# Graph attention and expert attention on one core: attention of layer 1 and projections of layer 2 in one stage, one exponential per score

## What was changed

`project` and `largest_sources` go; `attend_and_project` does layer 1's attention, layer 2's two projections and its largest scores in one block. h stays in SBUF. Three blocks of h are normalized during the attention, the other seven during the projections, one ahead of need. Block 0 is transposed before the last head's units. The count table is read again block by block and masked during the projections of the last blocks. A unit now takes, on VectorE, max(level0 + 0.8 s, level1), then one exponential with bias 0.2 s, then the clamp and the count. `attend` serves layer 2 alone, with the same single exponential; its skip bias is added to the shift row once, where before GpSimd added it to every block.

```diff
-                for i, slope in enumerate((1.0, SLOPE)):
-                    last = dve.tensor_scalar(src_col[:, b, :, i], terms[:, b, 0, :], slope, None, ALU.mult)
-                last.then_inc(scores_ready, 1)
+                dve.tensor_tensor(src_col[:, b, :, :], terms[:, b, 0, :].unsqueeze(2).broadcast_to([P, HEADS, 3]),
+                                  slopes[:, :, :], ALU.mult).then_inc(scores_ready, 1)
...
-def project(nc, kt, heads, width, normalized, x, residual, weights, skips, w_skip, b_skip, a_src, a_dst, ident,
-            eps_half, xl, src_col, dst_col, skip):
...
+def attend_and_project(nc, table, table_2, table_in, weights, w2, xl_rows, src_col, levels, bias, gain, shift, skip,
+                       w_skip, a_src, a_dst, residual, counts, skip_2, xl_2, src_col_2, dst_col_2, levels_2,
+                       sum_columns, ident, eps_half, slopes, places):
...
+    WIDE, F, F2, AHEAD = 4, HC, C_IN, 2
+    windows = [(first, min(WIDE, NB - first)) for first in range(0, NB, WIDE)]
+    rounds = [(w, head) for w in range(len(windows)) for head in range(HEADS)]
+    ROUNDS, UNITS, LEVELS = len(rounds), len(rounds) * NB, 2 * NB
+    WEIGHTS, PART = len(places["weight"]), F // 2
+    def end_of(r):
+        return (r + 1) * NB
+    INVERT, TAKE = 2, 3
+    STAGES = ("add_bias", "statistics", "center", "scale", "close")
+    EARLY = 3
+    stage_at = {end_of(HEADS - 1) + 4 + (b * len(STAGES) + i) * 2: (stage, b)
+                for b in range(EARLY) for i, stage in enumerate(STAGES)}
+    weight_at = {14 + 3 * k: k for k in range(HKT)}
+    skip_at = {k: end_of(2 * HEADS + r) + at for k, (r, at) in enumerate(((0, 3), (1, 2), (1, 5), (2, 2), (2, 5)))}
+    raw_at = {end_of(HEADS - 1) + 10 + 2 * k: k for k in (0, 1)}
+    SKIPS_EARLY = len(skip_at)
+    high_of = {at: k for k, at in skip_at.items()}
+    MASKS = {7: range(0, 3), 8: range(3, 6)}
+    MASKS_LAST = range(6, NB - 1)
...
+        ps_t, ps_w, ps_s = (banks[:, i * BANK:(i + 2) * BANK] for i in (2, 6, 0))
+        turn, ps_l = banks[:, 2 * BANK:2 * BANK + NPAD], banks[:, 5 * BANK:6 * BANK]
...
+            def score(n):
+                r, s, w, head, first, wide = of_unit(n)
+                if s == 0:
+                    dve.wait_ge(level_in[r % 2], 32 * (r // 2 + 1))
+                if n >= WEIGHTS:
+                    dve.wait_ge(used, n - WEIGHTS + 1)
+                dve.scalar_tensor_tensor(out=weight[n % WEIGHTS][:, 0:wide], in0=level[r % 2][:, 0, 0:wide],
+                                         scalar=src_col[:, s, head, 2:3], in1=level[r % 2][:, 1, 0:wide],
+                                         op0=ALU.add, op1=ALU.max).then_inc(scored, 1)
+            def weigh(n):
                 r, s, w, head, first, wide = of_unit(n)
                 dve.wait_ge(exp_ready, n + 1)
-                dve.tensor_tensor(weight[n % WEIGHTS][:, 0:wide], steep[n % STEEP][:, 0:wide],
-                                  weight[n % WEIGHTS][:, 0:wide], ALU.max).then_inc(larger_ready, 1)
-            def weigh(n):
-                r, s, w, head, first, wide = of_unit(n)
-                dve.wait_ge(larger_ready, n + 1)
                 dve.scalar_tensor_tensor(out=weight[n % WEIGHTS][:, 0:wide], in0=weight[n % WEIGHTS][:, 0:wide],
                                          scalar=1.0, in1=table[:, s, first * P:first * P + wide], op0=ALU.min,
                                          op1=ALU.mult).then_inc(weight_ready, 1)
...
+            for n in range(AHEAD):
+                score(n)
+            for t in range(UNITS + INVERT):
+                if t + AHEAD < UNITS:
+                    score(t + AHEAD)
+                if t < UNITS:
+                    weigh(t)
+                r = (t - INVERT) // NB - 1
+                if (t - INVERT) % NB == 0 and 0 <= r < ROUNDS - 1:
+                    invert(r)
+                if t in stage_at:
+                    stage, b = stage_at[t]
+                    {"add_bias": add_bias, "statistics": statistics, "center": center, "scale": scale,
+                     "close": close}[stage](dve, b)
+                if t - 4 in weight_at:
+                    parted.low_tile(dve, weight_at[t - 4], weight_at[t - 4] % 2)
+                if t - 1 in high_of:
+                    skip_low(dve, high_of[t - 1])
+            invert(ROUNDS - 1)
...
+            def exponential(n):
+                r, s, w, head, first, wide = of_unit(n)
+                act.wait_ge(scored, n + 1)
+                act.activation(weight[n % WEIGHTS][:, 0:wide], weight[n % WEIGHTS][:, 0:wide], ACT.Exp,
+                               bias=src_col[:, s, head, 1:2]).then_inc(exp_ready, 1)
...
+            exponential(0)
+            for t in range(UNITS + TAKE):
+                if t + 1 < UNITS:
+                    exponential(t + 1)
+                r = (t - TAKE) // NB - 1
+                if (t - TAKE) % NB == 0 and 0 <= r < ROUNDS - 1:
+                    take(r)
+                if t - 3 in weight_at:
+                    k = weight_at[t - 3]
+                    parted.high_tile(act, k, k % 2, 16 * (k // 2 + 1))
+                if t in high_of:
+                    skip_high_part(high_of[t])
+            act.wait_ge(weight_ready, UNITS)
+            act.wait_ge(turned, 1)
+            act.activation(xT[0][0][:, :, :], ps_t.rearrange("p (k c) -> p k c", k=HKT), ACT.Copy).then_inc(high_moved, 1)
+            take(ROUNDS - 1)
+            for k in range(SKIPS_EARLY, HKT):
+                skip_high_part(k)
...
+            for n in range(UNITS):
+                r, s, w, head, first, wide = of_unit(n)
+                if n == UNITS - NB:
+                    transposes(pe, 0)
+                pe.wait_ge(weight_ready, n + 1)
+                if s == 0 and w == 0:
+                    pe.wait_ge(xl_in[head], 16)
+                if s == 0 and r >= 2:
+                    pe.wait_ge(taken, r - 1)
+                for k in range(wide // P):
+                    last = pe.matmul(sums[r % 2][:, k, 0:HID + 1], weight[n % WEIGHTS][:, k * P:(k + 1) * P],
+                                     xl[:, head, s, :], start=(s == 0), stop=(s == NB - 1))
+                last.then_inc(used, 1)
...
+            for b in range(NB):
+                if EARLY + b < NB:
+                    sp.wait_ge(h_ready, EARLY + b + 1)
+                    if EARLY + b + 1 < NB:
+                        sp.dma_start(skip_t[:, :], skip[EARLY + b + 1, :, :]).then_inc(skip_in, 16)
+                    else:
+                        load_tab(0)
+                        load_tab(1)
+                if b in MASKS:
+                    for s in MASKS[b]:
+                        load_tab(s + 2)
+                if b == NB - 1:
+                    for s in MASKS_LAST:
+                        if s + 2 < NB:
+                            load_tab(s + 2)
+                    sp.wait_ge(product, NB)
+                    for s in range(NB):
+                        sp.dma_start(table_2[:, s, :], counts[s, :, :]).then_inc(table_in[s], 16)
+                sp.wait_ge(skip_ready, b + 1)
+                sp.dma_start(skip_2[b, :, :], out[b % 2][:, :]).then_inc(skip_out, 16)
+                if b + 2 < NB:
+                    sp.wait_ge(skip_out, 16 * (b + 1))
+                    sp.dma_start(out[b % 2][:, :], residual[b + 2, :, :]).then_inc(res_in[b % 2], 16)
+                if b == NB - 1:
+                    sp.wait_ge(level_moved, 1)
+                    sp.dma_start(levels_2, level_T[:, :]).then_inc(stored, 16)
...
+            low_part(0)
+            for k in range(SKIPS_EARLY, HKT):
+                skip_low(dve, k)
+            for b in range(NB):
+                if b + 1 < NB:
+                    low_part(b + 1)
+                if b:
+                    close_skip(b - 1)
+                if EARLY + b < NB:
+                    add_bias(dve, EARLY + b)
+                    statistics(dve, EARLY + b)
+                if b == NB - 1:
+                    for s in MASKS_LAST:
+                        mask(s)
+                scores(b)
+                if b == NB - 1:
+                    mask(NB - 1)
+                keep_low(b)
+                if EARLY + b < NB:
+                    center(dve, EARLY + b)
+                    scale(dve, EARLY + b)
+                    close(dve, EARLY + b)
+                for s in MASKS.get(b, ()):
+                    mask(s)
+            least, larger = cols[:, 0, :], cols[:, 1, :]
+            to = dst_col_2[:, :, 0]
+            link = Chain(dve, order)
+            dve.wait_ge(low_turned, 1)
+            link(dve.tensor_reduce(least, turn.rearrange("p (b s) -> p b s", b=NB), axis=AX.X, op=ALU.min))
+            link(dve.tensor_tensor(larger, to, least, ALU.subtract))
+            link(dve.scalar_tensor_tensor(out=larger, in0=larger, scalar=SLOPE, in1=larger, op0=ALU.mult, op1=ALU.max))
+            dve.tensor_tensor(both[:, 0, :], to, larger, ALU.subtract).then_inc(level_ready, 1)
```

(199 more changed lines are left out.)

723 lines of the change are left out of this document (281 added, 442 removed).

## The computation

```python
def gat_conv(x, edge_index, W, a_src, a_dst, bias, heads, out_ch, concat):
    xl = (x @ W).reshape(n, heads, out_ch)
    alpha_src = jnp.einsum('nhc,hc->nh', xl, a_src)
    alpha_dst = jnp.einsum('nhc,hc->nh', xl, a_dst)
    e = jax.nn.leaky_relu(alpha_src[src] + alpha_dst[dst], 0.2)
    m = jax.ops.segment_max(e, dst, num_segments=n)
    e = jnp.exp(e - m[dst])
    s = jax.ops.segment_sum(e, dst, num_segments=n)
    out = segment_sum(xl[src] * (e / (s[dst] + 1e-16))[:, :, None], dst, n)
    return out.reshape(n, heads * out_ch) + bias
h0 = x
h = relu(layer_norm(gat_conv(x, edge_index, W1, a_src1, a_dst1, b1, 4, 256, True), g1, be1))
h = h + (h0 @ Wr1 + br1)
h1 = h
h = layer_norm(gat_conv(h, edge_index, W2, a_src2, a_dst2, b2, 1, 768, False), g2, be2)
h = h + (h1 @ Wr2 + br2)
```

## Baseline

| what | value |
|---|---|
| time, median of 3 (lowest to highest) | 1388.28 us (1385.33 to 1389.57) |
| the profiled execution: time, and span | 1391.34 us, 1389.7 us |
| PE busy | 1180.2 us, 85% |
| DVE busy | 800.8 us, 58% |
| ACT busy | 550.4 us, 40% |
| larger exponential, L1212 (DVE), 128x512 | 0.686 us each, 80 times |
| times the count, L1219 (DVE), 128x512 | 0.684 us each, 80 times |
| the two exponentials, L1301 and L1305 (ACT), 128x512 | 0.716 and 0.719 us each, 80 times |
| attention sums of layer 1, L1361 (PE), 128x257 | 800 matmuls, first at 310.8, last at 508.0 us |
| projections of layer 2, L966 (PE) | from 539.24 us; PE idle from 720.0 us on |
| attention sums of layer 2, L1361 (PE) | 600 matmuls, from 760.3 to 869.0 us |
| one block's normalization, 128x1024 (DVE) | L1243 1.219, L1248 2 x 0.681, L1255 1.280, L1260 1.280, L1267 1.218 us |

### One profiled run, no edit

The page is one execution under the profiler, slowest core; times in us unless marked ns, Lnnn a source line. Parts: engine busy times, 40 slices in busy tenths (PEclk is TensorE's granted clock), DMA queues, the critical chain, the costliest instruction groups (busy, mean ns, idle before and its releaser), DMA issues. The chain is left out here.

```text
span 1389.7 us, 17910 instructions
## 1 busy us (share of the span) xinstructions
PE 1180.2 (85%) x6229; PEld 971.3 (70%) x6229; DVE 800.8 (58%) x1742; ACT 550.4 (40%) x1017; POOL 211.0 (15%) x275
## 2 busy tenths in 40 slices
PE   2799999839999745999971999179999999999798
PEld 1466678628887534888861888158867886886698
DVE  7998979967799994322226698642232232123143
ACT  4887752228887732110115564241132123113110
POOL 5444522000000000211100000340020002002010
PEclk9899999959999987999985999579999999999899
DMA  4411112336123236222114022511001002000032
GB/s 142 148 60 52 58 43 84 155 103 228 53 76 99 80 106 212 87 76 75 46 55 136 26 87 69 192 44 52 1 24 46 0 0 68 0 0 23 35 110 94
DMA packets 49231, 105.85 MB, mean 76 GB/s; under 512 B 6139, under 2 KB 23135, under 8 KB 49166
## 3 DMA queue, kind: packets, MB, share of 16 engines
q1 hardware_dynamic: 44542, 90.39, 19.7%
q10 hardware_dynamic: 3456, 9.70, 1.9%
q0 software_dynamic: 1168, 4.95, 1.2%
HBM read 74.15 MB, written 30.87 MB: 76 GB/s over the span
## 5 line engine op out<-in xcount | busy, mean ns | idle before, releaser
L1361 PE MATMUL sums<-xl,weight 128*128 128x257 f32 x800 | 182.8, 387 | 26.9 <-DVE weight L1219 26.7
L1361 PEld LDWEIGHTS sums<-xl,weight 128*128 128x128 f32 x800 | 151.2, 192 | 58.3 <-DVE weight L1219 37.8
L1301 ACT ACTIVATE steep<-level_t,src_col 128x256 f32<-128x256 f32 (+1 forms) x170 | 102.4, 602 | 36.2 <-DVE weight L1212 22.3
L1212 DVE TENSOR_TENSOR weight<-steep,weight 128x256 f32<-128x256 f32 (+1 forms) x170 | 92.2, 542 | 31.0 <-ACT weight L1305 30.7
L1361 PE MATMUL sums<-xl_high,weight 128*128 128x512 f32 (+1 forms) x400 | 101.4, 345 | 9.9 <-DVE weight L1227 9.9
L1305 ACT ACTIVATE weight<-level_t,src_col 128x256 f32<-128x256 f32 (+1 forms) x170 | 102.3, 602 | 13.4 <-PE sums L1361 13.4
L1219 DVE SCALAR_TENSOR_TENSOR weight<-weight,table 128x256 f32<-128x256 f32 (+1 forms) x170 | 92.4, 543 | 0.0
L1391 POOL TENSOR_TENSOR w_expert_low<-w_raw,w_expert_high 128x1536 fp32r<-128x1536 f32 x12 | 41.2, 3440 | 321.7 <-ACT w_expert_high L1386 321.7
L728 PE MATMUL banks<-weight_high,xT 128*128 128x512 f32 x240 | 87.6, 418 | 1.4 <-DVE xT L393 1.4
L728 PE MATMUL banks<-skips_high,xT 128*128 128x512 f32 x240 | 86.5, 413 | 0.0
L966 PE MATMUL ps_w_p<-weight_high,xT_p 128*128 128x512 f32 (+1 forms) x320 | 81.6, 343 | 3.1 <-PE ps_t_p L950 2.4
(11 more groups left out here) (252 smaller groups left out, 2640.7 us busy)
## 6 DMA issues: line engine op xcount, KB each, us to landing
xl_rows<-xl_t SPq DMA_DIRECT2D x10, 514.0 KB, 3.4
xl<-xl_rows SPq DMA_DIRECT2D x4, 1285.0 KB, 9.4
skip<-out_p SPq DMA_DIRECT2D x10, 512.0 KB, 2.9
skip_t<-skip SPq DMA_DIRECT2D x10, 512.0 KB, 4.3
h<-h SPq DMA_DIRECT2D x10, 512.0 KB, 2.9
xt_p<-h SPq DMA_DIRECT2D x10, 512.0 KB, 4.7
w_raw<-in_L_ffn_Wqk SPq DMA_DIRECT2D x6, 768.0 KB, 6.6
level_t<-levels SPq DMA_DIRECT2D x16, 256.0 KB, 4.2
```

Of the source, the lines that this page charges most:

```text
L1212: dve.tensor_tensor(weight[n % WEIGHTS][:, 0:wide], steep[n % STEEP][:, 0:wide], weight[n % WEIGHTS][:, 0:wide], ALU.max).then_inc(larger_ ...
L1301: act.activation(steep[n % STEEP][:, 0:wide], level[u][:, 0, 0:wide], ACT.Exp, bias=src_col[:, s, head, 0:1])
L1361: last = pe.matmul(sums[r % 2][:, k, bank, 0:columns], of[:, k * P:(k + 1) * P], right, start=(s == 0 and i == 0), stop=(s == NB - 1 and i ...
```

## On the chip

Change in run time: -5.6%.

The kernel after takes 1311.44 us (median of four, 1310.47 to 1311.91) against 1388.78 us on the same chip. The ratio is 0.9443, with a 95% interval of 0.943 to 0.9457. That is faster by 77 us, inside the predicted range of 1310 to 1342 but 15 us under the predicted 1326.

What follows compares the result with a forecast made beforehand. TensorE was taken to bound the changed stages except in three stretches where it stands still or starves. Gains of 12 + 25 + 25 = 62 us take 1388.3 to 1326 us, range 1310 to 1342.

Steps and rivals of the forecast that it cites:

- Layer 1's attention: Last two thirds of this stage: TensorE loses 14.8 us while VectorE is full; moving five blocks' normalization out gains 12 us.
- The stretch between attention and projections: TensorE's wait from the last sum at 508.3 us to the first product at 539.24: 31 becomes 6, gaining 25 us.
- The stretch before layer 2's attention: TensorE's wait from 720.0 to 760.27 us for masks, transposes and levels through DRAM: 40 becomes 15, gaining 25 us.
- The score costs what the larger operation cost: In the attention on VectorE, the score operation replaces the "larger" one at the same price.
- stay at PE's pace: Layer 2's projections (180.8 us) keep TensorE's pace, VectorE having some 12 to 17 us of work per 18 us block.
- The strongest way to the other side: Score, exponential, count series: 170 units each wait one exponential more (0.6 us), losing 102 us, giving 1428 us; slower: chance 0.03.

## Afterwards

### Why the forecast of a large gain held and its size was 15 us short

**Main cause.** PE (TensorE) stood still between the stages, or waited in short pieces for its weights inside the attention, for about 75 us less. The two stretches between the stages fell from 30.8 to 2.5 and from 40.1 to 11.4 us, 57 of the 79.6 us between the profiled spans. Layer 1's attention fell by 18.4 us, because VectorE normalizes five blocks of h less under it: with seven blocks instead of three normalized there, the attention took 198.6 us again instead of 179.2, and the kernel 1329.7 instead of 1311.4. The single exponential is at most a small part: put alone into the kernel before, it made the time 1394.0 instead of 1388.8 us, and with a second exponential put back into the kernel after, the time was 1312.6 against 1311.4 us and the attention 182.0 against 179.2 us.

**Where the 15 us come from.** The forecast gain was 62 us; the traces show 79.6. Of the 17.6 us more, layer 1's attention has 8.4, the projections 6.3, and the two stretches between the stages 1.3 and 1.7; the rest is 1.3 us won in layer 2's attention and as much lost ahead of layer 1's. In the medians, 77.3 us apart, it is 15.

**The stretch between attention and projections: right.** The prediction took 31 us to fall to 4, and it fell to 2.5. In the trace of before it consists of two late blocks' normalization (to 524.95 us), the end of the block until the reload is issued at 529.11, the reload until 532.57, and then the transposes of two blocks, at a granted clock of 0.53 for the whole stretch, with the copies of the first:

```profile
523.73 1.22 DVE L1267 SCALAR_TENSOR_TENSOR h<-h,skip_t 128x1024 f32<-128x1024 f32 x1
529.11 0.82 SPq L809 DMA_DIRECT2D xt_p<-h  x2
534.57 1.02 ACT L913 ACTIVATE xT_p<-ps_t_p 128x1024 fp32r<-128x1024 f32 x1 [24.87 <-PE ps_t_p L950]
```

No run put these back one by one, so their shares are read from the trace, not tested.

**The stretch before layer 2's attention: right in mechanism, 2 us cautious.** 40 us were to become 13, and became 11.4. With the masks of the count table put back behind the last scores the kernel took 1325.8 us, 14 more, and in its trace this stretch and the projections together took 16.4 us more. That agrees with the trace of before, where the masks ran from 728.79 to 745.25 us:

```profile
728.79 0.89 DVE L1036 TENSOR_SCALAR lowest_l<-absent_l,src_col 128x1280 f32<-128x1280 f32 x1 [7.75 <-ACT absent_l L1024]
732.12 13.13 DVE L1039 SCALAR_TENSOR_TENSOR lowest_l<-absent_l,src_col,lowest_l 128x1280 f32<-128x1280 f32 x8 [0.53 <-ACT absent_l L1024]
```

So the masks are about 16 of the 28.7 us. The 8.7 us before them (the change of block and the first read of the count table) and some 4 us of transposes and level arithmetic that now lie under the last products are the rest, by the trace; no run tests them. The levels still go through DRAM, 10.0 us from their store to the first sum, where it was 9.6. The prediction allowed for their store to queue behind the last skip store and the table's reload. Little of that showed: from the store to the issue of the levels' reload it is 3.4 us, where it was 2.2.

**Layer 1's attention: the step that was mis-sized.** The prediction added up PE's idle time, 14.8 us, took 12 of it as gain, and charged 2 us for block 0's transposes: 10 net. It became 18.4. The idle time is not the whole loss of a starved PE. Two PE rows, of the kernel before and of the kernel after, in the narrow units (those of the last window, with two destination blocks):

```profile
497.13 2.00 PE L1361 MATMUL sums<-xl,weight 128*128 128x257 f32 x8 [0.54 <-DVE weight L1219]
```

```profile
462.65 17.59 PE L1073 MATMUL banks_m<-xl,weight_m 128*128 128x257 f32 x80
```

Undisturbed, eight matmuls take 1.76 us (17.59 / 10). Starved, they count 2.00 us busy and 0.54 idle, so 0.78 us is lost and only 0.54 shows as idle. By counts: in the window from 420 to 508.4 us PE did 194 + 116 = 310 matmuls in 88.4 us; at 0.22 us each they need 68.2, so 20 us were lost, not 14.8. Against that, block 0's transposes inside the attention cost 0.9 us (481.60 to 482.47), not the 2 us charged. "Perfetto Trace Analysis" of the Trainium skill, section "Identifying the Most-Contended Engine", says that matmul busy share is not a good measure of how close PE is to its roofline, because pipelined instructions look smaller in the trace. This trace agrees: the same eight matmuls are 1.76 us in a stream and 2.00 us busy when starved. The reason given for the gain, VectorE's normalization, was right, as the run with seven blocks shows.

**"The score costs what the larger operation cost": wrong.** The prediction gave the new operation that forms the larger score the price of the old one that took the larger exponential. It costs 0.745 against 0.686 us. This is why the single exponential alone lost 4 us in layer 1's attention, where VectorE set the pace: some 60 units at 0.06 us. In the kernel after VectorE has room for it.

**The projections: "stay at PE's pace", 6 us off.** They fell from 180.9 to 176.6 us although the masks' transposes (1.3 us) moved in; the prediction added 2. It took the old stretch for PE's full pace. But PE waited there for its own transposes in each block before going on: the same wait put into the kernel after makes the stretch 179.0 us, so it is worth 2.4. In the timed runs this effect is not resolved (1312.7 against 1311.4 us). Beside that wait, the kernel before lost some 0.24 us in seven of its eight turns from transposes to products, 1.6 us, whose cause is open. The first block ran at a granted clock of 0.95, 0.9 us of 18, and at the remaining turn PE waited 0.8 us for the low half of an operand that is held in two parts. The four make 5.7 us, where 5.6 are to be explained. VectorE had less work per block than the 12 to 17 us that the prediction named, 8.3 to 12.9.

**The strongest way to the other side did not come.** The prediction's danger was that each of the 170 units waits for one exponential more, 102 us in all. The series score, exponential, count runs with the score two units and the exponential one unit ahead; PE waited 0.4 us in all for weights in layer 1's attention.

### What to carry to other kernels

Where PE starves in short pieces, take the loss from the number of matmuls and their undisturbed spacing, not from its idle time. Elementwise work of a full engine is worth moving to a neighbouring stage in which that engine has time, and stages that hand over on the chip, with the next stage's first operand prepared before the last unit, here lose 2.5 us instead of 31. Relieving an engine that nobody waits for gains nothing (ScalarE in the kernel before), and its price lands on the engine that took over the work. The answer can change with the kernel: once VectorE was relieved, a second exponential filled ScalarE in the last units (29.97 of 31.30 us), and the attention took 2.8 us more in the trace.

### What the runs showed that was not expected

A VectorE instruction with a per-partition scalar read from SBUF took about 0.06 us longer than one of the same form and size with a constant. Two groups of the kernel after (busy, mean ns of one), the score with such a scalar and the clamp and count without:

```profile
L961 DVE SCALAR_TENSOR_TENSOR weight_m<-level_m,src_col 128x512 f32<-128x512 f32 x80 | 59.4, 745 | 18.0 <-DMA level_m<-levels 8.9 <-PE banks_m L1073 8.7
L969 DVE SCALAR_TENSOR_TENSOR weight_m<-weight_m,table 128x512 f32<-128x512 f32 x80 | 54.8, 685 | 0.0
```

The table of before held it already: at 128x1024, 1.280 us (L1255, L1260) with such a scalar and 1.218 (L1267) without. The arithmetic of these pairs differs too, and no run changes the scalar alone.

A pause of PE cost more than its length: with the masks behind the last scores, PE stood for 15 us, and the next 34 matmuls took 2.2 us longer, at a granted clock of 0.50 at first.
